# Adjacency attention: lag of block 0's weighted sums, place of one mask pack, and banks of one projected half

**Profiler page.** How to read it: one execution, slowest core, us unless ns; L and a number is a source line. 1 busy time by engine, 2 the same in 40 slices (tenths; PEclk the granted TensorE clock), 3 DMA queues, 4 the chain that set the end, 5 groups by cost and what they waited for, 6 DMA issues and landing times.

```text
span 2102.8 us, 38808 instructions
## 1 busy us (share of the span) xinstructions
PE 2075.3 (99%) x12160; PEld 1215.5 (58%) x12160; DVE 1568.8 (75%) x1915; ACT 1577.5 (75%) x1727; POOL 136.4 (6%) x123
## 2 busy tenths in 40 slices
PE   6999999999999999999999999999999999999998
PEld 4777655555555555555555555555555555555676
DVE  5888867768686786867768686776868678686776
ACT  4777777777777777777777777777777777777775
POOL 3545100000000000000000000000000000000000
PEclk8999999999999999999999999999999999999999
DMA  8777876767667676766767677676766767676673
GB/s 165 187 192 182 168 156 131 158 140 160 131 133 165 131 160 134 161 137 132 158 140 160 131 150 148 134 156 134 165 134 131 159 138 160 131 159 140 135 151 65
DMA packets 557398, 310.16 MB, mean 147 GB/s; under 512 B 20272, under 2 KB 545584, under 8 KB 557360
## 3 DMA queue, kind: packets, MB, share of 16 engines
q1 hardware_dynamic: 556624, 309.15, 68.5%
q10 hardware_dynamic: 736, 0.52, 0.1%
HBM read 297.53 MB, written 12.06 MB: 147 GB/s over the span
## 4 chain that ended last, share of the span: by engine, by line
PE 97%; DVE 1%; DMA 1%; SPq 1%; issue 0%; POOL 0%; ACT 0%; POOLq 0%; DVEq 0%; ACTq 0%
PE acc L724 37%; PE acc L725 19%; PE sc L693 10%; PE sc L692 10%; PE sc L691 10%; PE acc L666 2%; PE acc L710 1%; PE acc L712 1%; PE acc L714 1%; PE acc L736 1%; PE acc L735 1%; PE acc L737 1%; DMA raw<-adj 1%; PE acc L678 1%; SPq L180 0%
## 5 line engine op out<-in xcount | busy, mean ns | idle before, releaser
L724 PE MATMUL acc<-xc,ph 128*128 (+1 forms) x3584 | 1189.0, 379 | 0.3 <-ACT acc_s L364 0.3
L463 DVE SCALAR_TENSOR_TENSOR ex<-mask,ex 128x1024 f32<-128x1024 int8 x512 | 645.5, 1261 | 480.0 <-ACT ex L355 477.9
L725 PE MATMUL acc<-xc,pl 128*128 (+1 forms) x3584 | 976.9, 273 | 0.0
L355 ACT ACTIVATE ex<-sc 128x1024 f32<-128x1024 f32 x512 | 524.7, 1025 | 461.6 <-PE sc L693 460.9
L469 DVE TENSOR_TENSOR pl<-ex,ph 128x1024 f16<-128x1024 f32 x512 | 625.6, 1222 | 0.0
L724 PEld LDWEIGHTS acc<-xc,ph 128*128 128x128 f16 x3584 | 350.6, 98 | 424.1 <-ACT acc_s L372 2.0
L344 ACT ACTIVATE packed<-raw 128x1024 int8<-128x1024 int32 x512 | 542.7, 1060 | 7.1 <-DMA raw<-adj 7.1
L350 ACT CAST ph<-ex 128x1024 f16<-128x1024 f32 x512 | 531.7, 1038 | 0.4 <-DVE ex L463 0.4
L725 PEld LDWEIGHTS acc<-xc,pl 128*128 128x128 f16 x3584 | 350.7, 98 | 87.6
L691 PE MATMUL sc<-kk,qh 128*128 (+1 forms) x1024 | 388.6, 380 | 0.0
L692 PE MATMUL sc<-kk,qh 128*128 (+1 forms) x1024 | 388.6, 379 | 0.0
(11 more groups left out here) (75 smaller groups left out, 793.0 us busy)
## 6 DMA issues: line engine op xcount, KB each, us to landing
raw<-adj SPq DMA_DIRECT2D x1024, 256.0 KB, 4.5
x_row<-x SPq DMA_DIRECT2D x96, 128.0 KB, 3.7
xt<-x_t SPq DMA_DIRECT2D x15, 512.0 KB, 5.9
out<-y SPq DMA_DIRECT2D x60, 128.0 KB, 3.9
y<-x SPq DMA_DIRECT2D x32, 128.0 KB, 2.7
k_split<-acc_s SPq DMA_DIRECT2D x14, 256.0 KB, 5.3
kk<-k_split SPq DMA_DIRECT2D x14, 256.0 KB, 4.1
xt<-x_t SPq DMA_DIRECT2D x2, 256.0 KB, 3.8
```

What stands on the lines that cost most here:

```text
L355: nc.scalar.activation(ex[:, s % EB, :], sc[:, (s + 1) % 2].rearrange("p a n -> p (a n)"), ACT.Exp, scale=1.0 / SCALE ** 2).then_inc(exp_d ...
L463: nc.vector.scalar_tensor_tensor(both, mask[:, slot, :, STEP * pair:STEP * (pair + 1)].rearrange("p n a -> p a n"), 0.0, both, ALU.is_gt, ...
L724: nc.tensor.matmul(acc[:, t, :], ph[:, slot, cols], x_both, start=(first and u == 0), stop=False)
L725: last = nc.tensor.matmul(acc[:, t, 0:D], pl[:, slot, cols], x_hi_u, start=False, stop=(stop and u == STEP - 1))
```

**Starting point.**

| | before |
|---|---|
| time, median of 3 runs | 2101.53 us (2100.46 to 2101.57) |
| profiled execution: time / span | 2104.55 us / 2102.8 us |
| TensorE (PE) busy | 2075.3 us, 99% |
| VectorE (DVE) busy | 1568.8 us, 75% |
| ScalarE (ACT) busy | 1577.5 us, 75% |
| GpSimd (POOL) busy | 136.4 us, 6% |

**Computes.**

```python
def _cos_normalize(x):
    n = jnp.linalg.norm(x, axis=-1, keepdims=True)
    return x / jnp.maximum(n, 1e-4)

# features: x (8192, 256); adj (8192, 8192) int32; Wq, Wk (128, 256)
Qn = _cos_normalize(features @ Wq.T)
Kn = _cos_normalize(features @ Wk.T)
att = jnp.where(adj > 0, Kn @ Qn.T, -9e15)
att = jax.nn.softmax(att, axis=1)
prop_fea = att @ features
adj_mask = (jnp.sum(adj, axis=1) > 0).astype(features.dtype)[:, None]
prop_fea = adj_mask * prop_fea + (1.0 - adj_mask) * features
x = _layernorm(x + 0.5 * prop_fea + 0.5 * features, axis=-1)
```

**Change tried.** Four edits, all in block 0. The weighted sums run two steps behind the scores instead of three (`LAG_0`), and the first turn of block 1 adds the two steps that are left over instead of three. ScalarE packs both parts of the second adjacency chunk at the end of step 1, where before it packed one part in step 0 and one in step 1, each ahead of the square of that step. Half 5 is projected and transposed in banks 2 and 3, and with it the projections of halves 5 and 6 and the transposes of halves 5 and 6 wait for one half more. The first weighted sum waits for the split of four halves instead of six.

```diff
     LAG = 3
+    LAG_0 = 2
...
         def qk_p(h):
-            return acc[:, 0, :] if h in (1, 3, 5) else qk_bank
+            return acc[:, 0, :] if h in (1, 3) else qk_bank
 
         def qk_t(h):
-            return acc[:, 1, :] if h in (1, 3, 5) else tr_bank
+            return acc[:, 1, :] if h in (1, 3) else tr_bank
 
         def bank_users(h):
 
-            return h - 1 if h <= AHEAD + 2 else h
+            return h - 1 if h <= AHEAD else h
...
                 exps(n, n)
                 if n > 0:
                     high(n - 1, (n - 1) % EB)
-                c = n // CHUNK_STEPS + 1
-                if n % CHUNK_STEPS == 0:
-                    act.wait_ge(adj_loaded[c % 2], LOAD * (c // 2 + 1))
-                pack(CHUNK_STEPS * c, c % 2, n % CHUNK_STEPS)
+                if n > 1:
+                    c = n // CHUNK_STEPS + 1
+                    if n % CHUNK_STEPS == 0:
+                        act.wait_ge(adj_loaded[c % 2], LOAD * (c // 2 + 1))
+                    pack(CHUNK_STEPS * c, c % 2, n % CHUNK_STEPS)
                 if n + AHEAD < STEPS:
                     square(n + AHEAD)
                 x_high(n)
+                if n == 1:
+
+                    act.wait_ge(adj_loaded[1], LOAD)
+                    for part in range(2):
+                        pack(CHUNK_STEPS, 1, part)
...
                 if n == 0:
 
-                    pe.wait_ge(split_lo, 6)
+                    pe.wait_ge(split_lo, 4)
...
                 scores(n, 0, n, 0)
-                if n >= LAG:
-                    weighted_0(n - LAG, range(2))
+                if n >= LAG_0:
+                    weighted_0(n - LAG_0, range(2))
                 if n + AHEAD < STEPS:
                     project(n + AHEAD)
-                if n >= LAG:
-                    weighted_0(n - LAG, range(2, TB))
+                if n >= LAG_0:
+                    weighted_0(n - LAG_0, range(2, TB))
...
                     if block_start and isinstance(i, int) and i == 1 and s < LAG:
-                        weighted_0(n0 + s - LAG, range(TB))
+                        if n0 + s - LAG >= STEPS - LAG_0:
+                            weighted_0(n0 + s - LAG, range(TB))
```

**Estimate beforehand.** The prediction took VectorE's chain to pace block 0, with TensorE's remaining work at its end and TensorE full in later blocks; 3.9 + 2.7 + 2.6 - 1.2 = 8.0 us gained gave 2093.5 us, within 2089.0 to 2098.0 us.

**Effect.** Change in run time: -0.25%.

The changed kernel takes 2097.12 us (median of 10 runs, 2095.19 to 2099.30) against 2102.36 us (10 runs of the kernel before beside it, 2100.46 to 2103.68): 5.24 us less, a ratio of 0.9975 with a 95% interval from 0.9967 to 0.9984. The profiled execution took 2096.97 us, its span is 2095.2 us.

The account below looks back on a forecast made before the run.

Parts of the forecast that it names:

- The chain: Block 0: VectorE's normalisations at L438, 6.22 us apart, set the pace; an earlier start just shifts all later blocks.
- The first stall: Sum of squares at 28.08 us, waiting 5.54 us for ScalarE's square behind the second adjacency chunk's pack: 3.9 us gained.
- the second stall: VectorE's 3.33 us wait at 50.15 us, behind first weighted sums waiting 5.0 us for banks: 2.7 us gained.
- the end of block 0: TensorE has one weighted step less there, 24 matmuls: 2.62 us gained, before about 1.2 us subtracted.
- the 1.2 us: Deduction at block 0's end: low halves come late with two steps of lag and no projections left.
- the 0.4 us for a low half: Slower case's assumed wait for low halves per step, over some 30 steps: 12 us against 8 gained.
- The way in which it might have become slower: Shorter lag makes block 0's sums wait for low halves in all some 30 steps: 2105.5 us; slower 0.04.

**Why the prediction came out right in direction and too large in size.**

**The main cause.** The kernel became 5.24 us faster (2102.36 to 2097.12 us) because VectorE's chain in the start of block 0, which sets the pace of that block, lost two stalls: waits for ScalarE's square of 5.54 us and 3.33 us in the trace of before, neither of which is in the changed kernel's. The pack's move alone was worth 2.74 us, and the new banks with the shorter lag, without the pack's move, 2.44 us; together 5.2 us, which is what both gave at once (closer than the noise warrants: the two intervals are 0.8 to 4.6 us and 1.3 to 5.0 us). With pack and banks kept and the lag set back to 3, 4.70 us of it were still there. So the shorter lag in itself had no effect that stands clear of the noise.

**The chain was read rightly.** The forecast said that VectorE's normalisations, 6.22 us apart, set the pace, and that an earlier start of this chain would be handed on to the end unchanged. In the changed kernel they are still 6.22 us apart, and the fifteen blocks from block 1's first weighted matmul to the end took 1873.56 us against 1873.58 us before. 2097.12 us lies in the range that was given (2089.0 to 2098.0 us).

**The first stall was sized from one execution.** The forecast took 3.9 us from a stall of 5.54 us, and the pack's move alone measured 2.74 us. The stall ended with a DMA, and its length was that execution's own: a second trace of the same kernel had 3.57 us, and the kernel with the new lag and banks but the pack in its old place 2.14 us. Two things made it so long in the first trace. ScalarE was ready for the pack at 20.73 us, in the second trace only at 22.14 us, and the chunk was there at 26.51 us against 25.94 us: of the 1.98 us that the pack waited longer, 1.41 us are the chain's earlier start, which the wait swallowed, and only 0.57 us a later landing. So the size of the first stall depends on the trace that it is read from: from the first to the seventh normalisation the changed kernel took 26.46 us against 31.62 us in the first trace and 29.66 us in the second, 5.16 or 3.20 us less, on either side of the forecast's 3.9 us. With the pack moved alone the second stall was longer (3.85 us), which is one reason why that run measured less than either. The forecast kept back 1.6 us of the stall for packing in one go and for half 5's lost bank; in the changed kernel the two packs cost VectorE 0.85 us of waiting, and with the pack moved alone and the old banks that wait was not there.

**The second stall went as forecast.** The forecast took 2.7 us for it; the banks and the lag without the pack measured 2.44 us. It is the banks that did it: with the lag back at 3 the way from the first to the last normalisation stayed the same (182.07 us against 182.00 us). The first sums had waited 5.0 us for half 5 to leave its bank, and the next projection stood behind them. From the seventh to the eighth normalisation the changed kernel took 6.22 us, against 9.62 us and 9.00 us in the two traces of the kernel before: 3.4 or 2.8 us less. What the forecast did not see is that most of the stall (an estimated 2.3 of 3.33 us) came from TensorE's clock, which had fallen during those 5.0 us (last section).

**The step that failed: the end of block 0.** The forecast counted 2.6 us of TensorE's work (one weighted step) as gone there, less 1.2 us for low halves that come late, so 1.4 us gained. The stretch from the last normalisation to block 1's first weighted matmul took 27.83 us against 27.75 us: nothing was gained. TensorE's work was not what ended last. That matmul waits for ScalarE's copy of block 0's sums; the copy stands in ScalarE's list behind the pack of an adjacency chunk; the pack waited 1.72 us for the chunk's DMA; and the sync engine had issued that DMA only after its wait for the last store of keys and four loads of x. Before, the same chain was there with 0.5 us of waiting, so TensorE, one weighted step earlier, ran into it. With that one load put ahead of the wait and of the loads of x, the stretch took 26.00 us and the kernel 2095.81 us. With this load order and lag 3 it took 27.30 us, so the lag is worth 1.3 us there once the load is not in its way. That is close to the forecast's 1.4 us, and its deduction of 1.2 us had the right size: with the load first and lag 2 TensorE stood still for 1.3 us ahead of four weighted steps there, 0.6 us of it put down to low halves by the profile, and with lag 3 it did not. What the forecast left out was the way through ScalarE and the DMA, which took the gain in the changed kernel.

**The sum.** 3.9 + 2.7 + 1.4 = 8.0 us was forecast; 2.7 + 2.4 + 0 = 5.1 us is what the parts measured, and 5.24 us what the change did. No row stood behind the 1.2 us and the 0.4 us for a low half; that the 1.2 us came out near the 1.3 us of the gaps is in part luck. The way in which it might have become slower, a wait for low halves in every step, did not come: there were two such waits, 0.6 us in all, both behind the last normalisation.

**What stays open.** The times of the kernels with lag 2 and lag 3 overlap in their intervals, so that the lag is worth nothing in the changed kernel rests on the traces, one of each. Why the second chunk's DMA lands earlier in some executions than in others was not tried: it was issued from 11.30 us on where it was there at 26.51 us, from 11.69 us where at 25.94 us, and from 12.70 us where at 24.68 us, so the one issued first landed last.

**What to carry to other kernels.**

A wait that ends with a DMA has no fixed length: it shrinks when the work ahead of it starts later. Compare when the wait ends in two or more traces, and take a term from it only as a range. The profiled execution's own time is a weak hint here: 2104.55 us lay above all ten runs timed beside the changed kernel (up to 2103.68 us), but three of 28 further runs of the same kernel were slower still (up to 2105.50 us). When work is taken off the busiest engine at a seam between two stages, follow what its first instruction of the next stage waits for, through the lists of the other engines back to the DMA queue; what stands there in program order may hold it at the same time as before. Two edits that seem to belong together (a shorter lag, and the banks that allow it) are worth measuring apart, since here one of them did the work.

**What the runs showed of the hardware.**

TensorE's clock had a part in the second stall that the forecast did not see. These are windows of the kernel before (busy us and number of each engine, then the granted clock, the DMA share and GB/s):

```profile
25.00:30.00 5.00, 1.06 (x5) 0.58 (x4) 0.86 (x2) 3.49 (x7) 0.95 (x1) 0.82 1.20 190
30.00:35.00 5.00, 4.16 (x12) 2.54 (x13) 4.90 (x6) 3.91 (x8) 2.18 (x3) 0.50 0.51 133
...
40.00:45.00 5.00, 0.96 (x5) 0.73 (x6) 3.85 (x7) 2.41 (x3) 3.12 (x3) 0.68 1.04 219
45.00:50.00 5.00, 5.00 (x24) 3.84 (x22) 1.83 (x2) 0.47 (x1) 0.00 (x0) 0.63 0.43 122
```

In each of the two stalls TensorE was busy for about 1 us of 5, and the clock fell behind it: from 30 to 35 us the granted clock is 0.50, its lower level of 1.2 GHz, and from 40 to 50 us 0.68 and 0.63, a mean of both levels. The Trainium skill's page "TensorE: Matmul & The Clock Gate", Part 1, says that an idle array's clock is halved; the trace agrees, with 0.50 granted from 30 to 35 us. The first sums met this. In TensorE's timeline of before, twelve matmuls and a projection at the lower level, and then at full clock:

```profile
44.04 0.37 PE L710 MATMUL acc<-xc,ph 128*128 128x256 f16 x1 [5.02 <-DVE acc_s L448]
...
46.55 2.94 PE L666 MATMUL acc<-w_t,xt 128*128 128x256 f32 x8
49.33 0.27 PE L710 MATMUL acc<-xc,ph 128*128 128x256 f16 x1
...
50.63 0.60 PE L678 MATMUL acc<-ident,acc_s 128*128 128x128 f32 x4
...
53.68 1.89 PE L666 MATMUL acc<-w_t,xt 128*128 128x256 f32 x8
55.41 0.27 PE L710 MATMUL acc<-xc,ph 128*128 128x256 f16 x1
```

Twelve matmuls of the sums took 2.51 us (44.04 to 46.55 us) against 1.30 us later (49.33 to 50.63 us), and the projection behind them 2.78 us (46.55 to 49.33 us) against 1.73 us (53.68 to 55.41 us). That is 2.3 us more ahead of the square that VectorE waited 3.33 us for, so the idle time ahead of the sums cost once more behind it; of the 3.33 us about 1.1 us would be left at full clock, by this estimate.

Two other traces bear it out. The projection behind the first twelve matmuls, and the matmul after it, in the second trace of the kernel before and with the pack moved alone:

```profile
45.99 2.31 PE L666 MATMUL acc<-w_t,xt 128*128 128x256 f32 x8
48.14 0.27 PE L710 MATMUL acc<-xc,ph 128*128 128x256 f16 x1
...
42.48 3.46 PE L672 MATMUL acc<-w_t,xt 128*128 128x256 f32 x8
45.78 0.27 PE L716 MATMUL acc<-xc,ph 128*128 128x256 f16 x1
```

The twelve matmuls took 2.51 us in both, as before. The projection took 2.15 us and 3.30 us against 2.78 us, 0.63 us less and 0.52 us more, and VectorE's second stall was 2.69 us and 3.85 us against 3.33 us, 0.64 us less and 0.52 us more. So the longer second stall with the pack moved alone is the time for which the projection ran at the lower clock (0.50 granted from 40 to 45 us there, 0.84 in the second trace). In the changed kernel the granted clock is 1.00 in every such window from 20 to 60 us. This is worked out from the rows; no run held the clock up alone.
